# Two steps of a graph network's stages between passes moved to other engines

**Profile.** The page is one execution under the profiler, slowest core; times in us unless marked ns, Lnnn a source line. Parts: engine busy times, 40 slices in busy tenths (PEclk is TensorE's granted clock), DMA queues, the critical chain, the costliest instruction groups (busy, mean ns, idle before and its releaser), DMA issues.

```text
span 11128.7 us, 143998 instructions
## 1 busy us (share of the span) xinstructions
PE 7339.6 (66%) x41494; PEld 6019.5 (54%) x41494; DVE 4777.9 (43%) x10878; ACT 1489.7 (13%) x2477; POOL 7588.8 (68%) x7855
## 2 busy tenths in 40 slices
PE   6888888878888888788888884244444443333334
PEld 3555555567777777677777773244444433333333
DVE  5555555565555556444444545433333341110112
ACT  3111111121111112322222221100000000000000
POOL 0777777757777775577766661577777757777775
PEclk9666666679988898999999997555555555555555
DMA  6222222233333332555555552222222222222222
GB/s 239 62 62 62 61 61 62 62 73 76 73 76 76 76 75 59 170 175 176 175 175 179 177 180 86 60 53 53 53 53 53 53 57 53 53 53 53 53 53 63
DMA packets 676580, 991.42 MB, mean 89 GB/s; under 512 B 276236, under 2 KB 483916, under 8 KB 676270
## 3 DMA queue, kind: packets, MB, share of 16 engines
q0 software_dynamic: 251008, 515.91, 17.4%
q1 hardware_dynamic: 425344, 473.35, 14.7%
q10 hardware_dynamic: 144, 1.32, 0.0%
HBM read 749.61 MB, written 240.34 MB: 89 GB/s over the span
## 4 chain that ended last, share of the span: by engine, by line
POOL 49%; issue 20%; PE 16%; DVE 8%; DMA 4%; DVEq 1%; POOLq 1%; ACT 1%; ACTq 0%; SPq 0%
POOL WORK L596 47%; PE BANK L1637 6%; PE BANK L1493 2%; DVE WORK L1262 2%; PE BANK L1625 2%; POOL cells L556 2%; DMA WORK<-tab,IDX 2%; DVE A L1220 1%; PE BANK L1615 1%; DMA cells<-WORK,IDX 1%; PE BANK L1607 1%; PE BANK L1447 1%; PE BANK L1448 1%; PE BANK L1462 1%; DMA tab<-WORK 0%
## 5 line engine op out<-in xcount | busy, mean ns | idle before, releaser
L596 POOL DMA_INDIRECT WORK<-tab,IDX x6272 | 5993.9, 956 | 2311.7 <-issue 2224.5
L1493 PE MATMUL BANK<-WORK 128*128 128x80 f32 x9408 | 2066.3, 410 | 2474.1 <-DMA WORK<-tab,IDX 2473.7
L1493 PEld LDWEIGHTS BANK<-WORK 128*128 128x128 f32 x9408 | 1954.1, 316 | 2709.9 <-issue 2223.0
L556 POOL DMA_INDIRECT cells<-WORK,IDX x1568 | 1537.4, 980 | 687.0 <-issue 464.1
L975 DVE TENSOR_TENSOR A<-A,BANK 128x80 f32 x784 | 185.6, 237 | 2664.0 <-PE BANK L1493 2556.0
L1567 PEld LDWEIGHTS BANK<-WORK 128*128 128x128 f32 x6272 | 837.8, 210 | 500.1 <-DVE WORK L1161 350.8
L1567 PE MATMUL BANK<-WORK 128*128 128x80 f32 x6272 | 842.2, 293 | 272.1 <-DVE WORK L1161 272.1
L1637 PE MATMUL BANK<-A,WORK 128*128 128x129 f32 x4800 | 716.4, 312 | 276.9 <-DVE WORK L1262 276.9
L1637 PEld LDWEIGHTS BANK<-A,WORK 128*128 128x128 f32 x4800 | 681.1, 226 | 293.8 <-issue 209.4
L1546 PE MATMUL BANK<-B2S,ONES 128*128 128x128 bf16 x3136 | 707.2, 226 | 0.0
L1615 PEld LDWEIGHTS BANK<-R,A 128*128 128x128 f32 x3136 | 513.7, 194 | 212.5 <-issue 197.6
(11 more groups left out here) (215 smaller groups left out, 8650.2 us busy)
## 6 DMA issues: line engine op xcount, KB each, us to landing
A<-cells SPq DMA_DIRECT2D x160, 975.0 KB
WORK<-tab,IDX POOLq DMA_INDIRECT x6272, 2.5
A<-in_rbf SPq DMA_DIRECT2D x196, 512.0 KB
tab<-WORK SPq DMA_DIRECT2D x100, 512.0 KB, 2.6
cells<-WORK SPq DMA_DIRECT2D x50, 780.0 KB, 6.2
A<-drow_d SPq DMA_DIRECT2D x196, 160.0 KB
tab<-WORK SPq DMA_DIRECT2D x100, 256.0 KB, 2.3
cells<-WORK,IDX POOLq DMA_INDIRECT x1568
```

Of the source, the lines that this page charges most:

```text
L556: pool.indirect_dma_start(cells, bass.IndirectOffsetOnAxis(IDX[:, j // 2, c:c + 1], 0), ring2[:, j, t, :], None).then_inc(rows_out[j], 16)
L596: pool.indirect_dma_start(ring[:, j, t, :], None, tabs[p], bass.IndirectOffsetOnAxis(IDX[:, j // 2, c:c + 1], 0))\
L1493: last = mm(BANK[4 + j % 2][:, 0:W], ring[:, j, t, :], sel[:, j % 2, t, :], start=(t == 0), stop=(t == GT - 1))
```

**Starting point.**

| what | value |
|---|---|
| time, median of 3 | 11120.27 us (11118.35 to 11120.43) |
| profiled execution, its own time | 11130.6 us |
| its span | 11128.7 us |
| busy share | PE 66%, VectorE (DVE) 43%, ScalarE (ACT) 13%, GpSimd (POOL) 68% |
| granted TensorE clock, mean | 0.707 |
| chain that ended last | POOL 49%, issue 20%, PE 16%, DVE 8%, DMA 4%, ACT 1% |

**Task.**

```python
# layer 2 (index 2): h2 = relu(layernorm(x))
msg = m(rbf) * (h2 @ Wl.T + bl)[src]
h = h2 + segment_sum(msg, dst)            # h2 kept until the messages are added
x = x + layernorm(h) * gamma + beta
# layer 3: two graph convolutions
norm_src = rsqrt(clip(deg_out, 1)); norm_dst = rsqrt(clip(deg_in, 1))
f = relu(layernorm(x))
for W, b in ((W1, b1), (W2, b2)):
    agg = segment_sum((h * norm_src[:, None])[src], dst)
    h = relu((agg * norm_dst[:, None]) @ W + b) + f    # h = f at first
x = x + h + f
```

**Change tried.** GpSimd, between the second and the third pass, copies each unit's rows from `hrow` to A1, and ScalarE no longer does; ScalarE waits for the copy of two units ago before it writes the slot again. In the two projections of layer 3, ScalarE multiplies each block of 128 columns in PSUM by its per-row factor while it copies it to `hT` (four activations a unit), one unit behind its staging copies; VectorE's product with that factor is gone.

```diff
--- before.py
+++ after.py
@@ -272,7 +272,8 @@
         s_var, s_sd, s_norm = sem("s_var"), sem("s_sd"), sem("s_norm")
         hrow_ok, turned, ht_ok, made, row_ok = (sem(n) for n in ("hrow_ok", "turned", "ht_ok", "made", "row_ok"))
         made0, row0_a, row0_v = sem("made0"), sem("row0_a"), sem("row0_v")
-        normed, scaled, affine, keep_ok = sem("normed"), sem("scaled"), sem("affine"), sem("keep_ok")
+        normed, scaled, affine, keep_ok, s_inv = (
+            sem(n) for n in ("normed", "scaled", "affine", "keep_ok", "s_inv"))
         fin = sem("fin")
         row_out = [sem(f"row_out{s}") for s in range(2)]
 
@@ -283,7 +284,7 @@
                    (row_ok, 2), (made0, UB + 1), (row0_a, 2), (row0_v, 2), (hist_mm, 1), (deg_ok, 1),
                    (h1_mm, 1), (h1_ok, 1), (h2_mm, 1), (h2_ok, 1), (w_mm, 1), (c_mm, 4), (c_ok, 2), (m_mm, 2),
                    (prod_ok, 2), (rank_ok, 1), (rt_ok, 1), (rank_mm, 2), (rows_mm, 4), (m_cp, 2), (idx_ok, 2),
-                   (cell_mm, 4), (cell_add, 2)]
+                   (cell_mm, 4), (cell_add, 2), (keep_ok, 2)]
         credits += [(s, 1) for s in moved + row_out + [y_out, emb_out, emb_ok]]
         credits += [(s, 4) for s in aggs.values()] + [(s, 2) for s in acc_done.values()] + [(s, 8) for s in msg_ok]
 
@@ -570,7 +571,14 @@
                 pool.wait_ge(cell_add, 2 * units_done(nq, 0) + 2)
                 apart(pool)
 
+            def keep_rows(u, s):
+                pool.wait_ge(hrow_ok, units_before(2, HROWS) + u + 3)
+                apart(pool)
+                pool.tensor_copy(A1[:, ds(UN * u, UN)], hrow[:, turn_slot(2, s)].rearrange("p b f -> p (b f)")).then_inc(keep_ok, 1)
+
             for p in range(5):
+                if p == 2:
+                    each_unit(pool, keep_rows)
                 for s in range(2):
                     pool.wait_ge(row_out[s], stored(p + 1, s))
                 if p == 2:
@@ -629,7 +637,20 @@
                         last = nc.scalar.activation(stage[:, slot(k, s), a, :], half[:, ds(UN * u, UN)], ACT.Copy)
                     last.then_inc(staged, 1)
 
-                each_unit(act, copy)
+                def scale_rows(u, s):
+                    s = slot(k, s)
+                    act.wait_ge(projected, units_before(k, SUMS) + u + 3)
+                    act.wait_ge(row_ok, units_before(k, ROWS) + u + 1)
+                    for b in range(UB):
+                        last = nc.scalar.activation(hT[:, s, b, :], BANK[s][:, P * b:P * b + P], ACT.Copy,
+                                                    scale=DEG[:, 1, ds(UB * u + b, 1)])
+                    last.then_inc(added, 1)
+
+                if k < 4:
+                    each_unit(act, copy)
+                else:
+                    act.wait_ge(s_inv, 1)
+                    ahead(act, 1, copy, scale_rows)
 
 
             root(0)
@@ -691,11 +712,9 @@
                 act.wait_ge(s_norm, which + 1)
 
                 def rows(u, s):
+                    if k == 2:
+                        act.wait_ge(keep_ok, u + 1)
                     h_rows(k, u, s)
-                    if k == 2:
-                        act.wait_ge(hrow_ok, units_before(k, HROWS) + u + 3)
-                        nc.scalar.activation(A1[:, ds(UN * u, UN)], hrow[:, turn_slot(k, s)].rearrange("p b f -> p (b f)"),
-                                             ACT.Copy).then_inc(keep_ok, 1)
 
                 each_unit(act, rows)
 
@@ -1197,7 +1216,7 @@
             v.wait_ge(staged, 2 + units_before(3, STAGED))
             for s in range(2):
                 v.wait_ge(row_out[s], stored(3, s))
-            v.wait_ge(keep_ok, UNITS)
+            v.wait_ge(keep_ok, UNITS + 2)
             nq = scatter_rounds(v)
             step(v.tensor_scalar(trash, IOB[:, 0:IT], float(P), float(TRASH), ALU.mult, ALU.add))
             step(v.tensor_scalar(trash, trash, res("rowno"), None, ALU.add))
@@ -1387,10 +1406,6 @@
                     used = 8 * (u - s)
                     s = slot(k, s)
                     t = hT[:, s]
-                    v.wait_ge(projected, units_before(k, SUMS) + u + 3)
-                    v.tensor_tensor(t, BANK[s][:, :].rearrange("p (b f) -> p b f", b=UB),
-                                    DEG[:, 1, ds(UB * u, UB)].unsqueeze(2).to_broadcast([P, UB, FEAT]), ALU.mult)\
-                     .then_inc(added, 1)
                     v.wait_ge(added, units_before(k, SUMS) + u + 3)
                     v.tensor_tensor(t, t, res(bias).unsqueeze(1).to_broadcast([P, UB, FEAT]), ALU.add).then_inc(fin, 1)
                     if k == 4:
@@ -1411,6 +1426,7 @@
             plain_pass(3)
             clip_degrees(1)
             invert_roots(1)
+            v.sem_inc(s_inv, 1)
             each_unit(v, conv_rows(4, "gb1"))
 
             step(v.scalar_tensor_tensor(out=X[:, :, :], in0=A1r, scalar=2.0, in1=X[:, :, :], op0=ALU.mult, op1=ALU.add))
```

**Effect.** Change in run time: -0.39%.

The kernel takes 11075.41 us (median of 6, 11067.24 to 11083.59) against 11119.2 us before (median of 6, 11112.48 to 11120.43): ratio 0.9961, 95% interval 0.9949 to 0.9973, so 44 us (0.4%) faster.

The account below looks back on a forecast made before the run. The prediction took three short stages between passes, each on the path that sets the end, to bound the change's effect. Its terms summed as 14 + 16 - 4 = 26 us saved, so 11094 us, range 11083 to 11107 us.

Parts of the forecast that it names:

- copy to GpSimd: Stage before layer 2, paced by ScalarE: moving its 25 copies of 0.63 us to idle GpSimd saves 14 us.
- first projection: Layer 3, paced by VectorE: without its division a unit takes about 2.45 us instead of 3.09, 16 us saved.
- last projection: End of the kernel: ScalarE's 2.3 to 2.4 us a unit replaces VectorE's 2.22 us as the pace, 4 us lost.
- mis-sized term: Layer 3 projections: ScalarE's copy of 0.63 us and four activations of 1.63 us take 2.3 to 2.4 us a unit.
- 1 us at the tail: End of the kernel: 1 us more lost, since the last division takes longer on ScalarE.
- The rival of the prediction: Before layer 2: GpSimd's copy over 3 us a unit withholds row buffers, 20 us lost, about 11130 us; slower given 0.04.

**Why the prediction missed its size.**

**The sign was right, the size was not.** The prediction gave 26 us, 11094 us, as the sum of 14 us (copy to GpSimd), 16 us (first projection) and 4 us lost in the last projection. Measured were 44 us. By the traces of the stages: 15.6, 16.9 and 12.2 us gained. The first two terms held within 2 us; the third had the wrong sign and was 16 us off, which is nearly all of the miss.

**The copy to GpSimd (right).** ScalarE set the pace of the stage, and the prediction took the price from the same loop ahead of layer 1, which has no copy: 40.4 us of activations against 56.8 us. It came to 39.4 us. With this part alone the kernel took 11106.1 us against 11122.9 us (ratio 0.9985, 0.9975 to 0.9994). The unmeasured price, GpSimd's copy of 512 elements a row, was put at about 1 us; it took 0.61 us, where ScalarE's had taken 0.63 us. The Trainium skill, "GPSIMD Engine Reference", section 4.1, says that an elementwise operation with one input runs on GpSimd at roughly line rate; the 614 ns against ScalarE's 630 ns agree. ScalarE still paces the stage after the change: its activations are busy for 39.1 us and wait 2.3 us in all, 1.6 us of them before the first. VectorE waits 7.6 us for stores to land, but behind the first activation ScalarE waits neither for VectorE nor for a store.

**The first projection (right in size).** VectorE's four steps of a unit were the pace, 3.09 us; without the division it was to be 2.41 us and is 2.36 us. The division on ScalarE was thought nearly as long as that, 2.3 to 2.4 us. In fact ScalarE waits 0.71 us in each unit for VectorE, so there the mis-sized term did no harm.

**The last projection (wrong: the price of ScalarE's turn).** A turn is ScalarE's work for one unit, a staging copy and four scaling activations. The prediction put it at 2.3 to 2.4 us (0.63 us, 1.63 us and waits), more than VectorE's 2.22 us, and concluded that the stage would lose 4 us: 3 by the pace and 1 at the tail. A turn without waits on others takes 1.56 us (1.02 + 0.54 by the starts), the units follow every 1.68 us, and the stage shrank from 61.1 to 48.9 us. With the division of this stage put back on VectorE, and the rest of the change kept, it took 61.0 us again and the kernel 11088.9 us. The 1 us at the tail held: from the start of the last unit's division to the end it was 4.8 us before (from 11123.9) and is 5.85 us now (from 11059.55). The pace alone is worth about 13 us the other way (0.54 us in 24 steps). Two parts of its price were wrong:

- *The kind of activation.* 1.63 us was read from activations that read SBUF and take a bias. The scaling reads PSUM and takes none: 1.14 us for four. Giving it a bias of zero made one activation 457 instead of 370 ns, the four 1.51 us, and the stage 55.3 us instead of 48.9 us, with 10.3 us of VectorE's idle time ended by ScalarE. So the bias (with the function that takes one) is 0.37 us of the 0.49 us; the 0.12 us left goes with reading SBUF rather than PSUM, or with the normalising activations' own function (Relu). The source was only compared on rows (630 against 595 ns for a copy of 512), not tried.
- *The sum of durations.* Consecutive activations overlap: the scaling starts 0.54 us after a copy recorded with 0.65 us, and the next copy 1.02 us after the start of four recorded with 1.14 us. So a turn is read from starts. With the four at 1.51 us the units followed every 1.9 us, 0.4 us more than the four, not 0.7 to 0.8 us more. An estimate from that: at the prediction's own 1.63 us the turn would have been about 2.05 us, still under VectorE's 2.22 us. So even the wrong price, read by starts, would have turned the forecast loss into a gain of about 3 us (0.17 us in 24 steps, less the 1 us at the tail).

Both could be read in the trace of before. Its groups (busy us, mean ns) hold an activation of 512 elements out of PSUM with a bias and one without; its timeline of the stage before layer 2 (second block, start us, us) shows a copy, the activations behind it, and the next copy:

```profile
L725 ACT ACTIVATE A<-BANK,R 128x512 f32<-128x512 f32 x392 | 269.4, 687 | 1411.4 <-PE BANK L1607 1411.4
...
L650 ACT ACTIVATE WORK<-BANK 128x512 f32<-128x512 f32 x100 | 59.5, 595 | 89.6 <-DMA tab<-WORK 62.4 <-PE BANK L1448 27.1
```

```profile
4461.40 0.63 ACT L697 ACTIVATE A<-WORK 128x512 f32 x1
...
4461.94 1.65 ACT L642 ACTIVATE WORK<-X,WORK 128x128 f32 x4
...
4463.73 0.63 ACT L697 ACTIVATE A<-WORK 128x512 f32 x1
```

The operand R in the first row is the bias: that row is 92 ns dearer, though its function also differs (Silu, against Copy). In the second block the activations start 0.54 us after a copy of 0.63 us. The whole turn there is 2.33 us (4461.40 to 4463.73), near the 2.3 to 2.4 us of the prediction. But that copy reads what the four activations have just written, and begins 0.14 us after they end. The staging copy doesn't read what the scaling writes, so it overlaps with it. The Trainium skill, "ScalarE: Activation LUTs", section "What ACT_TABLE_LOAD costs", states both: a per-partition pointer operand for bias or scale adds about 93 ns, and activations back to back overlap by about 93 ns. The runs agree: 87 ns for the bias, with the function that takes it, on 128 elements (457 - 370), and 0.09 us of overlap between the copy and the activations behind it.

**The rival of the prediction** (a GpSimd copy of over 3 us that withholds the row buffers, 11130 us) did not come: the copy was 0.61 us. Its price didn't add up as it was put: a first stage 20 us longer, with the other gains taken back, makes 11140 us; with the projections' forecast gain of 12 us kept it is 11128 us.

**A rival that the traces settle.** TensorE's granted clock rose in the two projections as well: its mean share of 2.4 GHz went from 0.52 (9008 to 9092 us) to 0.68 (8974 to 9041 us) in the first, and from 0.76 (11068 to 11128 us) to 0.93 (11017 to 11065 us) in the last; 0.5 is the lower level, 1.2 GHz. By the waits that isn't where the stages gained: before, VectorE's division waited for PE only once in each, 2.1 and 0.7 us, and now ScalarE's scaling waits for PE 1.8 and 2.1 us.

**What stays open.** After the change VectorE's waits in the last projection end with the landing of the store (7.4 us), while ScalarE's own turn of 1.56 us is close to the pace of 1.68 us. On one of the two row buffers VectorE's last step starts at 11040.24, 11043.64 and 11047.03, 3.4 us apart for two units, each time after 0.54 to 0.55 us that the landing of a store ended. That the store sets the pace was read from these waits, not tried.

**What to carry to other kernels.**

Price a step that moves to another engine by an instruction of the same form in the trace: same source memory, same operands (the bias cost 87 ns of 457 here), same width; and take an engine's turn from the distance of starts, not from the sum of durations. When a stage has two candidates for its pace within some 10% of each other, as 2.22 us and 2.3 to 2.4 us here, the sign of the term depends on that detail, and the range has to hold both signs. When a stage is shortened, look for who comes next: here, by the waits, the landing of the stores in the last projection, and in the first projection the clearing of A0 on GpSimd (10.77 us from 9030.12), which now ends 0.2 us before the first gather of the next pass at 9041.11.

**What the runs showed of the hardware that was not expected.**

With a bias of zero given to the scaling activations, ScalarE was hardly idle in the last projection (it waited 2.7 us for PE, in three waits), and the recorded durations crept up while the pace stayed: the staging copy is recorded with 0.64 us at 11029.16 and 1.01 us at 11061.31, and one scaling activation with 447 to 832 ns, while the turns stayed 1.9 us apart. In the first projection, where ScalarE waits, the same activation is 457 ns throughout (446 to 486). So a recorded duration is not always a price; the distance of starts is safer. What makes the records grow was not tried, and an engine that hardly rests is not enough for it: in the stage before layer 2 after the change ScalarE had almost no idle time either, and its activations stayed at 477 to 494 ns.
